# Job order, waits carried by instructions, and the last group's residual inside TensorE's accumulation, in a four-layer graph network

## What was changed

The list has the same kinds of jobs in another order. `wait_ge` instructions are replaced: a wait that is the last condition of a piece of work is carried by that instruction (`_wait_ge`), one that an earlier wait on the same semaphore already covers is not given again (`need`), and the rest stay instructions. For the last group, the transposed residual and the output bias are added as plain fp32 matmuls against the identity into the PSUM bank of `c_O`. The jobs `c_xr0.3`, `c_st3_0.3` and `c_st3_1.3` are gone, and VectorE takes the statistics and the centring from PSUM.

```diff
-    c_st3_0.2 c_oT1.3 c_O0.3 c_st3_0.3 c_rs3_0.2 c_rs3_0.3 c_O1.3 c_st3_1.3 c_rs3_1.3 c_zn3_0.2 c_zn3_0.3 c_zn3_1.3""".split()
+    C_exp1.3 c_rs3_0.1 C_turn2.3 C_turn0.3 C_turn3.3 C_turn1.3 c_xr0.2 c_oT0.2 C_out0.3 C_out1.3 c_zn3_0.1 c_oT0.3
+    c_O0.2 c_oT1.3 c_st3_0.2 c_O0.3 c_rs3_0.2 c_O1.3 c_zn3_0.2 c_rs3_0.3 c_zn3_0.3 c_rs3_1.3 c_zn3_1.3""".split()
...
+        def waiter(eng):
+            waited = {}
+            def need(sem, n):
+                if waited.get(sem.name, 0) < n:
+                    waited[sem.name] = n
+                    eng.wait_ge(sem, n)
...
             def link(ins):
                 links[0] += 1
                 ins.then_inc(dve_chain, 1)
-                eng.wait_ge(dve_chain, links[0])
+
+            def linked(ins):
+                return ins._wait_ge(dve_chain, links[0])
...
             def inverse_root(k, q, part, n):
-                eng.wait_ge(guessed[k], n + 1)
                 guess, square, root = (t[k][q][:, part, 0] for t in (rguess, rsquare, rstd))
                 link(eng.scalar_tensor_tensor(out=square, in0=guess, scalar=-0.5, in1=guess, op0=ALU.mult,
-                                              op1=ALU.mult))
-                link(eng.scalar_tensor_tensor(out=square, in0=mv[k][q][:, part, 1], scalar=LN_EPS, in1=square,
-                                              op0=ALU.add, op1=ALU.mult))
-                link(eng.scalar_tensor_tensor(out=root, in0=square, scalar=1.5, in1=guess, op0=ALU.add, op1=ALU.mult))
+                                                   op1=ALU.mult)._wait_ge(guessed[k], n + 1))
+                link(linked(eng.scalar_tensor_tensor(out=square, in0=mv[k][q][:, part, 1], scalar=LN_EPS, in1=square,
+                                                     op0=ALU.add, op1=ALU.mult)))
+                link(linked(eng.scalar_tensor_tensor(out=root, in0=square, scalar=1.5, in1=guess, op0=ALU.add,
+                                                     op1=ALU.mult)))
...
+                elif kind == "c_O" and q == GROUPS - 1:
+                    b, n, ps = placed(job)
+                    link(eng.bn_stats(stats["3"][q][:, c, :], ps[:, 0:D])._wait_ge(full[b], n))
+                    linked(eng.bn_aggr(mv["3"][q][:, c, :], stats["3"][q][:, c, :])).then_inc(var_last, 1)
+                    eng.scalar_tensor_tensor(out=row[q][:, c, :], in0=ps[:, 0:D], scalar=mv["3"][q][:, c, 0:1],
+                                             in1=wide("g3"), op0=ALU.subtract, op1=ALU.mult)\
+                       ._wait_ge(var_last, c + 1).then_inc(taken[b], 1)
...
                 elif kind in ("b_st1_", "c_st3_"):
                     statistics(kind[4], q, graphs_of(kind, c, q))
-                    if kind == "c_st3_" and q == GROUPS - 1:
-                        eng.wait_ge(var_done["3"], nth(job) + 1)
-                        for g in graphs_of(kind, c, q):
-                            ins = eng.scalar_tensor_tensor(out=row[q][:, g, :], in0=row[q][:, g, :],
-                                                           scalar=mv["3"][q][:, g, 0:1], in1=wide("g3"),
-                                                           op0=ALU.subtract, op1=ALU.mult)
-                        ins.then_inc(centred, 1)
...
-            def project(job, src, graphs, w, width, weights_ready, parts_ready):
+            def project(job, src, graphs, w, width, weights_ready, parts_ready, rest=None):
...
                 for at, g in enumerate(graphs):
+                    if rest is not None:
+                        need(late_loaded, 16)
+                        taken_from(latest(*group_jobs(parts(job)[2], "b_o0", "b_o1")))
+                        mm(ps[:, at * width:(at + 1) * width], ident[:, :], wide("b3o"), start=True, stop=False)
+                        for k in range(C):
+                            mm(ps[:, at * width + k * P:at * width + (k + 1) * P], rest[:, k, g, :], ident[:, :],
+                               start=False, stop=False)
...
                 elif kind == "c_O":
                     project(job, features[q], graphs_of(kind, c, q), W3_split["O"], D, weights("W3O"),
-                            parts_turned(f"c_oT{c}.{q}"))
+                            parts_turned(f"c_oT{c}.{q}"), rest=xT[q] if q == GROUPS - 1 else None)
```

More of the change, by code:

```diff
@@ L46 @@
 ORDER = """
[L47 to L71, removed]
@@ new lines @@
+    b_xT0.0 b_xT1.0 b_hi0.0 A_score.3 b_exp1.1 b_hi1.0 A_max0.3 A_max1.3 A_exp1.3 b_p1.1 A_out1.2 b_PT.1 A_out0.2
+    b_f0.0 A_exp0.3 A_max3.3 A_max2.3 p_mask.2 b_ctx0.1 b_f1.0 b_st1_0.1 b_x0.2 A_exp3.3 b_kb.0 b_rs1_0.1 A_exp2.3
+    b_zn1_0.1 b_exp2.0 b_p2.0 p_mask.3 A_turn1.3 A_turn0.3 b_t0.2 b_y1.2 b_t1.2 A_turn3.3 b_y0.2 p_W3K.0 A_turn2.3
+    b_xT1.1 b_RT.0 b_xT0.1 b_S.2 b_hi1.1 b_hi0.1 b_o0.0 b_exp1.2 A_out1.3 A_out0.3 c_split0.0 b_p1.2 b_o1.0 b_f0.1
+    b_f1.1 b_PT.2 c_split1.0 c_xr0.0 b_x0.3 b_ctx0.2 b_st1_0.2 c_K0.0 c_K1.0 b_y0.3 b_rs1_0.2 b_kb.1 b_t0.3
@@ new lines @@
+    C_max3.1 b_f1.3 C_exp0.1 C_out1.0 C_exp1.1 C_turn2.1 C_exp3.1 b_kb.3 c_Q0.2 c_K1.2 b_exp2.3 C_turn0.1 C_turn1.1
+    c_Q1.2 C_turn3.1 b_p2.3 c_K0.2 c_oT0.0 C_out0.1 C_score.2 C_max1.2 b_RT.3 C_exp1.2 C_max3.2 C_max2.2 c_O0.0
+    b_o0.3 b_o1.3 C_max0.2 C_exp2.2 c_split0.3 c_xr0.1 c_split1.3 c_V0.2 c_st3_0.0 C_out1.1 C_turn1.2 C_exp3.2
+    C_exp0.2 C_turn3.2 C_turn2.2 c_Q1.3 C_turn0.2 c_rs3_0.0 c_K0.3 c_zn3_0.0 c_Q0.3 c_K1.3 c_oT0.1 C_out0.2
+    C_score.3 C_max0.3 C_exp0.3 C_max1.3 C_max2.3 C_max3.3 C_exp2.3 c_V0.3 C_exp3.3 c_O0.1 C_out1.2 c_st3_0.1
@@ L244, in gnn_kernel, with hold, placed @@
         zn_done = sem("zn_done")
-        centred_early, centred = sem("centred_early"), sem("centred")
+        centred_early, var_last = sem("centred_early"), sem("var_last")
         out_ready = sem("out_ready")
         dve_chain, pool_chain = sem("dve_chain"), sem("pool_chain")
[L249 to L254, removed]
+        def waiter(eng):
[4 more added lines that the diff above has]
+                    eng.wait_ge(sem, n)
+            def hold(ins, sem, n):
+                if waited.get(sem.name, 0) < n:
+                    waited[sem.name] = n
+                    ins._wait_ge(sem, n)
+                return ins
+            return need, hold
+        def placed(job):
             b, n = plan.place[job]
-            eng.wait_ge(full[b], n)
             return b, n, general[b]
@@ L362, in _ @@
         def _(eng):
+            need, _ = waiter(eng)
             links = [0]
@@ L368, in link, with ready @@
                 ins.then_inc(pool_chain, 1)
-                eng.wait_ge(pool_chain, links[0])
+            def linked(ins):
+                return ins._wait_ge(pool_chain, links[0])
+            def ready(*jobs):
+                for b, n in plan.last(jobs):
+                    need(taken[b], n)
             def rest(lo, src, hi, done):
@@ L401, in _ @@
                     eng.tensor_scalar(far2[q][:, :, :], adj[q][:, :, :], -1.0, MASKED2, ALU.add, ALU.mult)\
                        .then_inc(made["far2"], 1)
-                elif kind == "c_st3_" and q < GROUPS - 1:
+                elif kind == "c_st3_":
                     part, n = span(kind, c, q), len(graphs_of(kind, c, q))
-                    eng.wait_ge(var_done["3"], nth(job) + 1)
-                    eng.wait_ge(late_loaded, 16)
+                    need(late_loaded, 16)
                     link(eng.tensor_tensor(row[q][:, part, :], row[q][:, part, :],
[L409 to L412, removed]
+                                                mv["3"][q][:, part, 0:1].broadcast_to([P, n, D]), ALU.subtract)._wait_ge(var_done["3"], nth(job) + 1))
+                    linked(eng.tensor_tensor(row[q][:, part, :], row[q][:, part, :],
+                                             wide("g3").unsqueeze(1).broadcast_to([P, n, D]), ALU.mult))\
+                        .then_inc(centred_early, 1)
@@ L431, in _, with ready @@
             act = eng.activation
+            need, _ = waiter(eng)
+            def ready(*jobs):
+                for b, n in plan.last(jobs):
+                    need(taken[b], n)
             def hi(job, dst, view):
-                b, n, ps = produced(eng, job)
-                act(dst, view(ps), ACT.Copy).then_inc(hi_out[b], 1)
+                b, n, ps = placed(job)
+                act(dst, view(ps), ACT.Copy)._wait_ge(full[b], n).then_inc(hi_out[b], 1)
             def take(job, dst, view=lambda ps: ps, **how):
-                b, n, ps = produced(eng, job)
-                act(dst, view(ps), ACT.Identity if how else ACT.Copy, **how).then_inc(taken[b], 1)
+                b, n, ps = placed(job)
+                act(dst, view(ps), ACT.Identity if how else ACT.Copy, **how)._wait_ge(full[b], n).then_inc(taken[b], 1)
             for job in ORDER:
@@ L476, in _ @@
                             last = act(expS[c][:, k, g, :], tiles[:, c, k, g, :], ACT.Exp, bias=negmax[:, c, k, g:g + 1])
+                            last._wait_ge(negmaxed[c], n + 1)
                     last.then_inc(exped[c], 1)
```

(95 more changed lines are left out.)

214 lines of the change are left out of this document (99 added, 115 removed).

## The program it belongs to

```python
q = (x @ Wq.T + bq).reshape(b, n, H, DK).transpose(0, 2, 1, 3)      # k and v alike
logits = jnp.einsum('bhqd,bhkd->bhqk', q, k) / np.sqrt(DK)
logits = logits + jnp.log(jnp.clip(adj, ADJ_MIN, None))[:, None, :, :]
attn = jax.nn.softmax(logits, axis=-1)
out = jnp.einsum('bhqk,bhkd->bhqd', attn, v)
out = out.transpose(0, 2, 1, 3).reshape(b, n, d)
out = out @ Wo.T + bo
return _layer_norm(x + out, gamma, beta)
```

## The kernel as it stood

| | before |
|---|---|
| median of 3 runs | 156.91 us (156.22 to 159.75) |
| the profiled execution's own time | 156.53 us |
| span of its slowest core (core 3) | 154.9 us |
| spans of the 8 cores | 151.3 to 154.9 us |
| TensorE (PE) busy | 130.8 us, 84% |
| VectorE (DVE) busy | 117.2 us, 76% |
| ScalarE (ACT) busy | 98.9 us, 64% |
| GpSimd (POOL) busy | 49.4 us, 32% |
| chain that ended last | PE 54%, DVE 17%, issue 15%, ACT 7%, DMA 4% |

### Its profile

How to read it: one execution, slowest core, us unless ns; L and a number is a source line. 1 busy time by engine, 2 the same in 40 slices (tenths; PEclk the granted TensorE clock), 3 DMA queues, 4 the chain that set the end, 5 groups by cost and what they waited for, 6 DMA issues and landing times.

```text
span 154.9 us, 6101 instructions; the slowest of 8 cores (151.3 to 154.9 us)
## 1 busy us (share of the span) xinstructions
PE 130.8 (84%) x2170; PEld 121.5 (78%) x2170; DVE 117.2 (76%) x327; ACT 98.9 (64%) x313; POOL 49.4 (32%) x66
## 2 busy tenths in 40 slices
PE   5998996919999999779979999999999999969300
PEld 5987986819898799668969999998999999947200
DVE  2250784817789888988864889988989998998873
ACT  3375890851946888499937689878894962931210
POOL 1304425201498804690057103303300350050500
PEclk9999999986999999999999999999999999999955
DMA  3999999930000000000000000000000001001003
GB/s 91 228 270 265 253 307 195 232 139 4 0 4 6 2 2 4 4 0 2 4 4 2 0 4 0 2 6 0 4 0 4 8 0 72 4 0 72 2 0 135
DMA packets 4493, 9.04 MB, mean 58 GB/s; under 512 B 496, under 2 KB 2160, under 8 KB 4336
## 3 DMA queue, kind: packets, MB, share of 16 engines
q1 hardware_dynamic: 4320, 8.53, 20.7%
q10 hardware_dynamic: 144, 0.13, 0.3%
HBM read 7.61 MB, written 1.05 MB: 56 GB/s over the span
## 4 chain that ended last, share of the span: by engine, by line
PE 54%; DVE 17%; issue 15%; ACT 7%; DMA 4%; DVEq 1%; SPq 1%; ACTq 0%
PE psum L852 13%; PE psum L864 12%; PE psum L905 8%; PE psum L830 6%; PE psum L919 4%; ACT expS L476 4%; PE psum L887 4%; DMA w<-w_in 4%; PE psum L1024 3%; DVE products L559 2%; PE psum L1006 2%; DVE row L694 1%; DVE negmax L602 1%; DVE pT L615 1%; PE psum L990 1%
## 5 line engine op out<-in xcount | busy, mean ns | idle before, releaser
L476 ACT ACTIVATE expS<-psum,negmax 128x128 f32<-128x128 f32 x128 | 36.1, 397 | 9.0 <-DVE negmax L602 8.8
L372 POOL TENSOR_TENSOR loT<-xT,hiT 128x256 fp32r<-128x256 f32 x18 | 12.9, 733 | 48.5 <-ACT hiT L523 23.8
L602 DVE TENSOR_REDUCE negmax<-psum 128x4 f32<-128x512 f32 x32 | 20.8, 683 | 5.5 <-PE psum L896 4.9
L615 DVE SCALAR_TENSOR_TENSOR pT<-adjT,psum 128x512 f32<-128x512 f32 x32 | 21.1, 682 | 1.5 <-PE psum L905 0.8
L905 PE MATMUL psum<-ident,expS 128*128 128x128 f32 x128 | 19.5, 284 | 0.3 <-ACT expS L476 0.3
L919 PE MATMUL psum<-v,pT 128*32 128x33 f32 x1024 | 12.8, 200 | 7.9 <-issue 6.8
L919 PEld LDWEIGHTS psum<-v,pT 128*32 128x32 f32 x1024 | 10.9, 111 | 9.4 <-issue 6.8
L905 PEld LDWEIGHTS psum<-ident,expS 128*128 128x128 f32 x128 | 15.2, 146 | 0.9 <-ACT expS L476 0.7
L438 ACT ACTIVATE queriesT<-psum,first 128x256 f32<-128x256 f32 x16 | 7.7, 498 | 6.5 <-PE psum L852 5.9
L887 PE MATMUL psum<-keysT,queriesT 32*128 32x128 f32 x256 | 10.7, 292 | 1.0 <-ACT keysT L438 0.7
L887 PEld LDWEIGHTS psum<-keysT,queriesT 32*128 32x128 f32 x256 | 9.1, 185 | 2.0 <-issue 1.8
(11 more groups left out here) (182 smaller groups left out, 386.4 us busy)
## 6 DMA issues: line engine op xcount, KB each, us to landing
row<-x_in SPq DMA_DIRECT2D x4, 256.0 KB, 10.9
w<-w_in SPq DMA_DIRECT2D x1, 1024.0 KB, 14.6
w<-w_in SPq DMA_DIRECT2D x1, 769.0 KB, 9.5
xT<-xT_in SPq DMA_DIRECT2D x3, 256.0 KB, 7.3
out<-row SPq DMA_DIRECT2D x3, 256.0 KB, 2.1
w<-factors_in SPq DMA_DIRECT2D x1, 640.0 KB, 12.5
spread<-spread_in SPq DMA_DIRECT2D x1, 513.0 KB, 11.2
w<-w_in SPq DMA_DIRECT2D x2, 256.0 KB, 5.9
```

Source lines behind the costliest of these rows:

```text
L372: return eng.tensor_tensor(lo, src, hi.bitcast(fp32), ALU.subtract).then_inc(done, 1)
L476: last = act(expS[c][:, k, g, :], tiles[:, c, k, g, :], ACT.Exp, bias=negmax[:, c, k, g:g + 1])
L602: eng.reduce_max(negmax[:, c].rearrange("p c g -> p (c g)"), tiles[:, c].rearrange("p c g j -> p (c g) j"), axis=AX.X, negate=True).then_i ...
L615: eng.scalar_tensor_tensor(out=pT[n % OUTS][c][:, :, :, :].rearrange("p c g j -> p c (g j)"), in0=flat(adjT[q][:, :, :]).unsqueeze(1).broa ...
```

## A guess before measuring

Bound by TensorE, full from 80 to 120 us, and VectorE, nearly full from 40 to 80 us and alone setting the end; 1.2 + 1.0 + 1.0 - 0.5 + 0.7 = 3.4 us won gave 153.5 us, range 150.5 to 157.

## Timing with the edit

Faster: a run takes 5.3% less time than it did.

The kernel after takes 148.45 us (median of 4 runs, 148.13 to 148.74) against 157.06 us before (4 runs): a ratio of 0.947, 95% interval 0.942 to 0.951. That is 8.6 us less, where 3.4 us were forecast.

A forecast was written before the change was run, and what follows sets the result against it.

The forecast's parts named there:

- the term for the carried waits: VectorE's path in the middle and tail: 0.04 us won per wait instruction that goes, 1.2 us and 1.0 us.
- The tail term: After 142 us, where VectorE alone sets the end: about 25 wait instructions go, 1.0 us won.
- That TensorE, full from 80 to 120 us, gives little away there: From 80 to 120 us TensorE is always busy, so neither cheaper waits nor another order can win much.
- That VectorE sets the end: After 142 us VectorE alone sets the end, with gaps between its small steps.
- That two additions of 0.42 us are won by the residual, 1.0 us: Last group: two additions of 0.42 us go with their gaps, 1.0 us won together.
- The matmuls that the forecast counted as free: Matmuls against the identity: about 0.86 us of TensorE for each of two graphs, counted as zero while it would wait for VectorE.
- That one addition moves into the tail and the order wins 0.7 us, net 0.2 us: c_xr0.2 moves behind the last C_turn, 0.5 us back; the new order recovers 0.7 us of TensorE's 4.2 us idle.
- The strongest way to the other side: New order makes TensorE wait 4 us where it never idled, plus 1.7 us of added matmuls: about 160.4 us.

## Afterwards

### Why the prediction was wrong

**The main cause.** VectorE's waits for its own step before, now carried by the next VectorE instruction, are the main cause. With nothing else of the waits changed, in the new order and with the new residual, the gain in mean core span rose from 2.3 to 6.7 us; the whole change wins 7.1 us. In the old kernel the same edit alone won 4.2 us, and the ratio was 0.976 (0.966 to 0.986). (The mean core span is the mean over the cores with a granted clock above 0.94; each gain is against the kernel before that ran beside it, and is uncertain by 0.4 to 1.0 us.)

**The step that failed: the term for the carried waits, above all for the stretch ahead of layer C.** The forecast took 0.04 us for each wait instruction that goes, on about 55 of them, 2.2 us together: 1.2 us in the middle, around 40 to 54 us, and 1.0 us in the tail. The runs showed 5.9 us for all waits in the old order and 4.8 us in the new one.

The unit was read off half of what stood there: behind a chained step the chain of waits has one piece of issue ahead of the wait instruction and one behind it, and the right reading is from one start to the next. The same pair of small VectorE steps comes 0.26 to 0.27 us apart before and 0.19 us after, so a wait costs 0.07 to 0.08 us.

Where the time was won shows which of the two terms was too small. With only the chain waits carried, in the new order, the first scores of layer C began at 85.17 us, for 88.91 us with every wait an instruction (means of eight cores): 3.7 us ahead of that point, where the forecast had 1.2 us. In the old order the same edit moved them from 89.48 to 85.69 us. On the slowest cores of the new order these scores began so, first with every wait an instruction, then with the chain waits carried:

```profile
90.49 1.17 PE L895 MATMUL psum<-keysT,queriesT 32*128 32x128 f32 x32
86.36 1.17 PE L915 MATMUL psum<-keysT,queriesT 32*128 32x128 f32 x32
```

The tail term came out near, by luck in its two factors: from the last addition of 128x512 in the output projection to the end VectorE took 10.73 us before and 9.45 us with the waits alone carried, and in the new order 9.01 and 7.85 us with and without the chain waits as instructions, 1.2 to 1.3 us for a forecast of 1.0 us. With the measured 0.07 to 0.08 us for a wait these are some 16 waits (an estimate), not 25, so that too small a unit and too large a count cancelled. Ahead of layer C nothing cancelled: 3.7 us are some 50 waits (an estimate), where the forecast counted 30; it had looked only at the part of the chain from 40 us on. These starts hold TensorE stalls of differing length (1.5 us in sum with the waits as instructions and 2.0 us with the chain waits carried in the new order; 4.7 and 2.9 us in the old one), so the old pair is the rougher.

**That TensorE, full from 80 to 120 us, gives little away there: right.** Between the first and the last scores of layer C the kernel before took 37.7 us, the one with the waits alone changed 37.6 us, and the whole change 36.6 us (means of eight cores).

**That VectorE sets the end: right.** With the whole change, the last thing that VectorE waited for on another engine was 0.20 us for TensorE before its last statistics, 4.5 us before its end.

**That two additions of 0.42 us are won by the residual, 1.0 us: about right.** With the old waits the residual part raised the gain from 0.8 to 2.3 us, with the new ones from 6.6 to 7.1 us. From the last addition of 128x512 in the output projection to the end it cut VectorE's time from 9.97 to 9.01 us and from 8.46 to 7.71 us. The matmuls that the forecast counted as free took 0.79 us for each graph (137.08 to 137.87 us and 138.67 to 139.46 us), where it had 0.86 us, and all that VectorE then waited for was the 0.20 us.

**That one addition moves into the tail and the order wins 0.7 us, net 0.2 us: near for the mean core, wrong for the slowest.** The order, this addition in it, is worth 0.8 us of mean core span alone and 0.7 us with the waits carried. On the slowest core, which is the metric, it is worth 1.5 us alone (157.5 to 156.0 us) and 3.6 us with the waits carried (152.4 us in 4 executions to 148.8 us in 2). The difference is the spread between the cores. In the old order the slowest core lay 2.6 us above the mean, and 3.0 and 3.2 us with all waits or the chain waits carried; in every kernel with the new order it lay 0.8 to 2.1 us above. The forecast had no term for this. The time in which TensorE's trace has "issue" as the reason of idling fell from 4.7 to 1.4 us (mean of eight cores, order alone), but all of its idle time only from 12.1 to 11.0 us: most of what was won there became waiting for VectorE and ScalarE. With the waits carried as well it is 8.2 us. That fewer stalls are what narrows the spread fits these numbers and is not shown.

**The strongest way to the other side did not come about.** TensorE did get a new wait for ScalarE in the new order, of 2.42 us near 48 us, but before 80 us, and the total was not slower.

**The sum.** 3.4 us became 7.1 us for a core: waits 5.9 for 2.2, order 0.7 for 0.2 with the moved addition, residual 0.5 for 1.0. The other 1.5 us of the 8.6 us are the smaller spread (2.6 us above the mean before, 1.1 us after), which came with the order.

### What to carry to other kernels

Where an engine works through short steps that read each other, let the next instruction carry the wait: here 82 of 6103 instructions were worth 4.4 us of 150.9 us. Price such an edit by the distance from start to start of one pair, and count every chained step on an engine that is near full, not only those on the piece of the chain that was looked at. Gains of such edits should not be added up unseen: with the chain waits carried, the other waits won 0.4 us in the new order and 1.7 us in the old one. And where the metric is the slowest of several cores, look at the spread as well as at the mean: the new order won 0.7 us on the mean and 3.6 us on the slowest core.

### What the runs showed of the hardware

**TensorE stops among its matmuls with no wait in the trace.** In the kernel before, TensorE's timeline has this inside one attention output, with all inputs there:

```profile
30.32 0.38 PE L919 MATMUL psum<-v,pT 128*32 128x33 f32 x19
34.17 0.88 PE L919 MATMUL psum<-v,pT 128*32 128x33 f32 x45 [3.48 <-issue]
```

The kernel after has one of 3.24 us among projections, near the same time. All eight cores have such stalls before, 3.8 to 6.8 us in sum, and 0.9 to 3.9 us after. They go with the span of a core: in the kernel with the waits alone changed, the core with 1.3 us of them took 143.5 us and the one with 7.1 us took 151.1 us. The DMA engines are still loading inputs then (95% busy from 28 to 30.5 us), and in the stretch from 30.5 to 34.3 us the DMA view lists, beside the data queue, a packet of an instruction queue:

```profile
q1 hardware_dynamic: 101, 0.66, 47.9%
q8 instruction: 1, 0.02, 1.5%
```

The Trainium skill, "Runtime: NRT & Kernel Launch", section "Instruction fetch mechanics", says that a sequencer refills its instructions in blocks through a DMA queue of its own, mostly hidden. That such a refill stood behind the input transfers fits the rows of this stall; no run here took the transfers away, so it is not shown. It can't be the whole account: two shorter stalls of the kernel before, 0.91 us before 64.23 us and 1.03 us before 79.60 us, came while the DMA view lists no packet at all.

**An idle TensorE can cost twice.** In the kernel after, TensorE idled 2.42 us before 48.85 us. In the stretches behind it the granted clock (the third number from the right) is lower, and a pair of matmuls of the same shape takes 0.63 us, then 0.40 us again. Each follows the pair before it by 0.43 us in the slow stretch and by 0.24 us later, at the levels of 1.2 and 2.4 GHz:

```profile
48.85:51.00 2.15, 2.15 (x12) 2.15 (x13) 2.08 (x7) 2.00 (x9) 1.22 (x2) 0.62 0.00 0
51.00:53.80 2.80, 2.80 (x14) 2.58 (x14) 1.80 (x8) 1.40 (x4) 0.14 (x1) 0.68 0.00 0
53.85:56.00 2.15, 2.15 (x19) 2.12 (x18) 1.94 (x7) 2.15 (x9) 0.00 (x0) 1.00 0.00 0
```

```profile
51.01 0.63 PE L871 MATMUL psum<-hiT,W0q_lo 128*128 128x256 f32 x2
...
55.93 0.40 PE L871 MATMUL psum<-hiT,W1qk_hi 128*128 128x256 f32 x2
```

Behind the 3.48 us stall of the kernel before it was the same: a granted clock of 0.50 from 34.2 to 36 us. It is no rule, though: behind the 3.24 us stall of the kernel after, on the same core as the rows above, the granted clock stayed at 1.00, while behind one of 3.17 us on another core it was 0.50 from 35 to 36.5 us.

**VectorE and GpSimd got in each other's way in the old tail.** One centring step of the kernel before took 1.20 us beside a GpSimd multiplication (145.42 to 146.51 us); its twin later took 0.48 us.

```profile
145.59 1.20 DVE L675 SCALAR_TENSOR_TENSOR row<-row,mv,spread 128x256 f32<-128x256 f32 x1
```

The new step reads PSUM and one SBUF tensor, not two, and took 0.48 us beside the same multiplication (141.13 us, GpSimd from 140.39 to 141.48 us). The Trainium skill, "GPSIMD Engine Reference", section "1. Specifications", says that the two engines share their SBUF interfaces, with contention from VectorE instructions that have two SBUF inputs; these three cases agree. In the kernel with waits and order changed but the old residual, the pair met too, and there VectorE's step took 0.48 us and GpSimd's 1.33 us for 1.09 us.
